# A mixture-of-experts kernel: GpSimd's order over the first four units, and where the shared expert's splits stand

**Profiler page.** How to read it: one execution, slowest core, us unless ns; L and a number is a source line. 1 busy time by engine, 2 the same in 40 slices (tenths; PEclk the granted TensorE clock), 3 DMA queues, 4 the chain that set the end, 5 groups by cost and what they waited for, 6 DMA issues and landing times.

```text
span 286.6 us, 4459 instructions
## 1 busy us (share of the span) xinstructions
PE 281.0 (98%) x1264; PEld 232.6 (81%) x1264; DVE 185.5 (65%) x261; ACT 117.7 (41%) x219; POOL 109.6 (38%) x75
## 2 busy tenths in 40 slices
PE   7999999999999999999999999999999999999995
PEld 7878878788888888888888888888888888888883
DVE  1778588866676567665756576666656666566553
ACT  2768545243434442334334433343344334443340
POOL 2000496433443344334443444344433443344330
PEclk9999999999999999999999999999999999999999
DMA  4621598454442334444333444444243444433004
GB/s 113 219 81 59 165 301 221 122 128 128 120 105 89 100 100 126 128 128 128 95 106 77 115 118 128 128 128 109 84 111 93 115 128 128 128 91 89 3 0 146
DMA packets 17696, 33.55 MB, mean 117 GB/s; under 512 B 2746, under 2 KB 8378, under 8 KB 17692
## 3 DMA queue, kind: packets, MB, share of 16 engines
q1 hardware_dynamic: 17644, 33.37, 41.4%
q0 software_dynamic: 48, 0.13, 0.2%
HBM read 32.18 MB, written 1.31 MB: 117 GB/s over the span
## 4 chain that ended last, share of the span: by engine, by line
PE 91%; DMA 3%; ACT 2%; DVE 1%; issue 1%; POOL 0%; SPq 0%; DVEq 0%; POOLq 0%
PE acc L649 10%; PE acc L651 10%; PE acc L650 10%; PE gate_ps L651 10%; PE gate_ps L650 10%; PE gate_ps L649 10%; PE up_ps L651 10%; PE up_ps L650 10%; PE up_ps L649 9%; PE acc L661 1%; DMA gathered<-in_cond_w,table_row 1%; DMA route_bc<-routing_dram 1%; DMA itok_sb<-in_itok 1%; DMA routing_dram<-route_t 1%; DVE inter_lo L517 1%
## 5 line engine op out<-in xcount | busy, mean ns | idle before, releaser
L313 POOL TENSOR_TENSOR inter<-inter,route_bc 128x512 f32<-128x512 f32 x64 | 104.6, 1637 | 164.3 <-DVE inter L511 134.8
L511 DVE TENSOR_TENSOR inter<-silu_sb,up_ps 128x512 f32<-128x512 f32 x64 | 44.0, 688 | 72.4 <-PE up_ps L651 69.1
L359 ACT ACTIVATE silu_sb<-gate_ps 128x512 f32<-128x512 f32 x64 | 38.2, 598 | 99.8 <-PE gate_ps L651 99.8
L517 DVE TENSOR_TENSOR inter_lo<-inter,inter_hi 128x512 fp32r<-128x512 f32 x64 | 76.2, 1193 | 0.2 <-ACT inter_hi L366 0.2
L649 PE MATMUL acc<-inter_hi,dp_hi 128*128 128x512 f32 x128 | 50.0, 391 | 0.1
L649 PE MATMUL gate_ps<-h_hi,gu_hi 128*128 128x512 f32 x128 | 50.0, 391 | 0.0
L649 PE MATMUL up_ps<-h_hi,gu_hi 128*128 128x512 f32 x128 | 49.9, 390 | 0.0
L651 PE MATMUL acc<-inter_hi,dp_lo 128*128 128x512 f32 x128 | 49.8, 389 | 0.0
L650 PE MATMUL acc<-inter_lo,dp_hi 128*128 128x512 f32 x128 | 49.8, 389 | 0.0
L651 PE MATMUL gate_ps<-h_hi,gu_lo 128*128 128x512 f32 x128 | 49.8, 389 | 0.0
L650 PE MATMUL gate_ps<-h_lo,gu_hi 128*128 128x512 f32 x128 | 49.8, 389 | 0.0
(11 more groups left out here) (79 smaller groups left out, 200.9 us busy)
## 6 DMA issues: line engine op xcount, KB each, us to landing
route_bc<-routing_dram SPq DMA_DIRECT2D x60, 256.0 KB, 3.9
gu_raw<-in_gu_w SPq DMA_DIRECT2D x32, 256.0 KB, 3.4
dp_raw<-in_dp_w SPq DMA_DIRECT2D x32, 128.0 KB, 2.1
x_sb<-in_x SPq DMA_DIRECT2D x2, 512.0 KB, 3.8
route_bc<-routing_dram SPq DMA_DIRECT2D x8, 128.0 KB, 2.9
xt_sb<-in_x_t SPq DMA_DIRECT2D x1, 1024.0 KB, 7.7
out_t<-out_sb SPq DMA_DIRECT2D x3, 256.0 KB, 2.0
routing_dram<-route_t SPq DMA_DIRECT2D x2, 130.0 KB
```

The lines of the kernel that those rows point to most:

```text
L313: pool.tensor_tensor(inter[:, j, :], inter[:, j, :], route_bc[:, s, half * HALF:(half + 1) * HALF], ALU.mult).then_inc(weighted, 1)
L359: act.activation(silu_sb[:, j % 2, :], gate_ps[:, j % 2, :], ACT.Silu).then_inc(silu_done, 1)
L511: dve.tensor_tensor(inter[:, j, :], silu_sb[:, j % 2, :], up_ps[:, j % 2, :], ALU.mult).then_inc(gated, 1)
L517: dve.tensor_tensor(inter_lo[:, j, :], inter[:, j, :], inter_hi[:, j, :].bitcast(f32), ALU.subtract).then_inc(inter_ready, 1)
```

**Timings so far.**

| what | value |
|---|---|
| median of 3 runs | 288.31 us (288.12 to 288.67) |
| the profiled execution, its own time | 288.17 us |
| its span | 286.6 us |
| TensorE matmul busy | 281.0 us (98%) |
| VectorE (DVE) busy | 185.5 us (65%) |
| ScalarE (ACT) busy | 117.7 us (41%) |
| GpSimd (POOL) busy | 109.6 us (38%) |
| first weighting, unit 0 | starts at 28.45, takes 1.29 us |
| route rows: six loads in a row from | 28.73 us (the first two are half 0 of pair 1) |
| route rows of half a token range, median from issue to landing | 2.9 us |
| first down product on TensorE | starts at 33.01 us |
| VectorE `gate` of iteration 2, unit 0 | starts at 51.02 us |
| VectorE idle ahead of the gates at 266.61 and 270.69 us (last iteration) | 1.09 and 1.36 us |

**Computes.**

```python
w = weights[conditions]; h = einsum('bct,bcd->bdt', x, w).reshape(1024, 256)
logits = h @ gate_w.T
topv, topi = top_k(logits, 8)
W = zeros((1024, 64)).at[arange(1024)[:, None], topi].set(softmax(topv))
gu = einsum('nh,eih->nei', h, gu_w)
gate, up = gu[..., :64], gu[..., 64:]
inter_w = silu(gate) * up * W[:, :, None]
out = einsum('nei,ehi->nh', inter_w, dp_w)
sh_out = (silu(h @ sh_gate_w.T) * (h @ sh_up_w.T)) @ sh_down_w.T
out = out + sigmoid(h @ sh_gate1_w.T) * sh_out
return x + out.reshape(x.shape)
```

**Modification.** GpSimd weights the units of iteration 0 in the order 0, 2, 1, 3 instead of 0, 1, 2, 3, and the last of them (unit 3) waits until VectorE has made the low part of unit 1. The waits on the count of weighted units are set to match. The shared expert's two high and low splits move, on ScalarE and VectorE, from the end of iteration 1 to the last iteration, one behind each of its first two units.

```diff
--- before.py
+++ after.py
@@ -32,6 +32,7 @@
 WARM_UP = 16
 UNITS = 2 * PAIRS
 LAG = 3
+FIRST_WEIGHTED = (0, 2, 1, 3)
 
 
 def adaln_moe_kernel(nc, x, x_t, itok, cond_w, router_w, gu_w, dp_w, sh_gu_w, sh_dp_w, out_t):
@@ -251,7 +252,10 @@
 
             def refill_route(i, s):
 
-                sp.wait_ge(weighted, i * 4 + (2 * s + 2))
+                if isinstance(i, int) and i == 0:
+                    sp.wait_ge(weighted, FIRST_WEIGHTED.index(2 * s + 1) + 1)
+                else:
+                    sp.wait_ge(weighted, i * 4 + (2 * s + 2))
                 load_route(i * 2 + (s + 2), s, slice(0, TOKENS), route_in[s])
 
             def refill_gu(i, s):
@@ -314,8 +318,10 @@
                                    route_bc[:, s, half * HALF:(half + 1) * HALF], ALU.mult
                                    ).then_inc(weighted, 1)
 
-            for j in range(SLOTS):
+            for j in FIRST_WEIGHTED[:-1]:
                 weight(0, j, True)
+            pool.wait_ge(inter_ready, 2)
+            weight(0, FIRST_WEIGHTED[-1], True)
             pool.wait_ge(sh_route_in, 16)
             for half in range(2):
                 pool.wait_ge(sh_gated, half + 1)
@@ -360,7 +366,10 @@
 
             def inter_split(i, j, first):
 
-                act.wait_ge(weighted, i * 4 + (j + 1))
+                if first:
+                    act.wait_ge(weighted, FIRST_WEIGHTED.index(j) + 1)
+                else:
+                    act.wait_ge(weighted, i * 4 + (j + 1))
                 if not first:
                     act.wait_ge(down_done, i * 4 + (j - 3))
                 act.activation(inter_hi[:, j % SLOTS, :], inter[:, j % SLOTS, :], ACT.Copy
@@ -447,13 +456,13 @@
             inter_split(0, 0, True)
             for j in range(SLOTS):
                 slot(1, j, first=True)
-            for half in range(2):
-                shared_inter_split(half)
             with act.Fori(2, PAIRS // 2 - 1) as i:
                 for j in range(SLOTS):
                     slot(i, j)
             for j in range(SLOTS):
                 slot(PAIRS // 2 - 1, j, end=True)
+                if j < 2:
+                    shared_inter_split(j)
             for j in range(SLOTS - LAG, SLOTS):
                 inter_split(PAIRS // 2 - 1, j, False)
 
```

**Forecast.** The prediction took TensorE to bound the kernel and subtracted its two stops, 288.31 - 0.38 - 0.33 = 287.6 us, with a range of 287.2 to 288.5 us.

**Outcome.** Run time stayed within half a per cent, down by 0.17%.

| | before | changed |
|---|---|---|
| median | 288.33 us (19 runs, 287.76 to 289.15) | 287.81 us (19 runs, 287.38 to 288.07) |
| span of the profiled execution | 286.6 us | 286.3 us |
| TensorE matmul busy | 281.0 us | 279.9 us |
| VectorE low part of the down weights (`dp_lo`), mean of 32 | 953 ns | 1031 ns |

The ratio is 0.9983 with a 95% interval of 0.9976 to 0.9990: the changed kernel is faster, by 0.5 us. Half a microsecond is less than the 0.71 us of the two stops that the change was priced by.

A forecast was written before the change was run, and what follows sets the result against it.

The forecast's parts named there:

- the two stops that the change was priced by: TensorE's late matmuls at 37.39 and 54.06 us, forecast to go for 0.38 and 0.33 us.
- the first stop: TensorE at the down product of unit 1, 37.39 instead of 37.13 us; forecast to go, gaining 0.38 us.
- the second stop: TensorE from 53.63 to 54.06 us, following the shared splits on VectorE; forecast to go, gaining about 0.33 us.
- the last iteration pays nothing back: Each moved shared split, 0.7 us, was to fit VectorE gaps of 1.09 and 1.36 us, costing nothing.
- unit 2 does not hold up the split of unit 0: GpSimd's unit 2 rows were to come after VectorE began its 32.06 us split, by only 0.1 to 0.2 us.
- The way to a slower kernel: Unit 2's weighting starts before VectorE's 32.06 us split, which takes 1.8 us; TensorE waits about a microsecond, ending at 288.7 us.
- slower by over 0.2%: Whole kernel: the forecast outcome of a time more than 0.2% longer, chance 0.09.
- the sum: Whole kernel: 288.31 less 0.38 and 0.33 us for TensorE's two removed stops gives 287.6 us.
- a gain over 0.2%: Whole kernel: the forecast outcome of a time more than 0.2% shorter, chance 0.56.
- the outcome given 0.35: Whole kernel: the forecast outcome of a time within 0.2% of the kernel before, chance 0.35.

**Why the prediction was right in its direction and too high in its gain.**

**The main cause.** The kernel is bound by TensorE, which issues a 512-column matmul every 0.23 us, and before the change broke that pace at 37.39 and 54.06 us, for 0.38 and 0.33 us. The change took both stops away and made a third, of 0.40 us, at 45.56. Ahead of it VectorE's subtraction for the down weights of iteration 1 (`dp_lo`) lasted 4.02 us beside GpSimd instead of 1.52, and the splits behind it came late. With a single wait that lets this subtraction run before GpSimd goes on, the stop vanished and the time went from 287.83 to 287.42 us. So the change is worth 0.93 us by the medians without the new stop, and 0.5 us with it, where 0.71 us were forecast.

**Right: the first stop, from GpSimd weighting units 2 and 3 beside VectorE's split of unit 1.** It was to go if unit 2 fills GpSimd's idle time and unit 3 waits. In the changed kernel that split took 0.69 us instead of 1.54 and the down product started at 37.11, on time; with the new order alone it started on time too (37.09), and in the old order with the moved splits alone the stop stayed.

**Right: the second stop, from the shared splits ahead of the gate of iteration 2.** With the moved splits alone nothing stopped at 54 (median 287.94 against 288.35 us, a gain whose interval just reaches zero); with the new order alone, shared splits in the old place, the stop was still there (54.02).

**Right: the last iteration pays nothing back.** The two shared splits take 0.68 and 0.69 us there, and VectorE still waits 0.37 and 0.64 us ahead of the gates behind them, where it waited 1.09 and 1.36 us before. TensorE has no stop there. Timeline of DVE in the changed kernel:

```profile
265.21 0.68 DVE L595 TENSOR_TENSOR sh_inter_parts<-sh_inter,sh_inter_parts 64x512 fp32r<-64x512 f32 x1
266.27 0.69 DVE L520 TENSOR_TENSOR inter<-silu_sb,up_ps 128x512 f32<-128x512 f32 x1 [0.37 <-PE up_ps L660]
...
269.02 0.69 DVE L595 TENSOR_TENSOR sh_inter_parts<-sh_inter,sh_inter_parts 64x512 fp32r<-64x512 f32 x1
270.35 0.69 DVE L520 TENSOR_TENSOR inter<-silu_sb,up_ps 128x512 f32<-128x512 f32 x1 [0.64 <-issue]
```

**Right, by a small margin: unit 2 does not hold up the split of unit 0.** The way to a slower kernel was that GpSimd starts unit 2 before VectorE starts that split, which would then take 1.8 us. GpSimd started at 32.26, VectorE at 32.07, 0.19 us apart. The time named for that case, 288.7 us, lies outside the stated range, which ends at 288.5, and is only 0.14% above 288.31, so the chance of "slower by over 0.2%" did not count it either.

**Wrong: the sum, 288.31 - 0.38 - 0.33 = 287.6 us, took it that nothing new would stop TensorE.** The first stop was followed only to its own end. TensorE without that stop wants the split of unit 3 0.43 us sooner, near 45.27 instead of 45.70. The reserve of the kernel before was 0.57 us (that split ended at 45.13), so 0.14 us were left. The delay of `dp_lo`, which ended at 43.70 instead of 41.74, made the split end at 45.50, 0.37 us later, and used them up. GpSimd's work behind the filled gap also came 0.54 us earlier (the shared multiplications at 37.91 instead of 38.45); that this is why `dp_lo` waited so long is not shown. What had to be added is +0.40 us: -0.38 - 0.33 + 0.40 = -0.31 us in the traces, where the spans differ by 0.3, against 0.52 us between the medians (0.3 to 0.7 by the interval). Left out of the sum, this term also made the chance of a gain over 0.2%, put at 0.56, look better than it was: the gain is 0.17% with an interval of 0.10 to 0.24%, so the outcome given 0.35 came.

**In part luck: that the sum missed by only 0.2 us.** The term left out is 0.40 us. It was half made up for by the two old stops, which are worth 0.93 us between the medians (0.55 to 1.18) and not 0.71. The 0.38 us of the first one were read from a single execution of the kernel before, which took 288.17 us, 0.16 less than the median; in the trace with the moved splits alone the same stop was 0.59 us. That it is usually larger than 0.38 us is likely, but two traces do not show it.

**Open.** Why VectorE's waiting subtraction lost two turns in a row in each trace of the new order, two in the one of the moved splits alone, and none in the one of the kernel before, where GpSimd also went straight from the shared multiplications to the next units. It is not the new order alone that brings it, since it came in the old order as well. That GpSimd's instructions were in its way is shown by the run with the extra wait; the rule by which a turn is given is not.

**What to carry to other kernels.**

When a stall is removed from the bounding engine, follow every later hand-over until the schedules meet again: that engine now asks for its next inputs earlier by what it gained, and a helper whose gap was filled arrives elsewhere earlier. Where VectorE and GpSimd both work on SBUF tiles, count GpSimd's unbroken stretches as well as its instructions: here a VectorE subtraction that waited in such a stretch was passed over twice. A short wait on GpSimd, which had time to spare, bought back 0.4 us here.

**What the runs showed of the hardware that was not expected.**

A VectorE subtraction that was already waiting when a GpSimd instruction ended did not always come next. A 128x256 one, which took 0.41 us where GpSimd was idle (the shared one at 31.74 in the changed kernel), lasted 4.02, 4.01 and 4.00 us in three traces, past two ends of GpSimd instructions, 3.37 us in a fourth and 1.52 us in the trace of the kernel before. GpSimd's own instructions took about 1.3 us in such a stretch, as alone (1.29 us), and 1.47 to 1.75 us where VectorE had its turn between them. It is a rare case: in the changed kernel's trace each of the other 125 such subtractions behind 28 us met at most one end of a GpSimd instruction, and none took over 1.8 us.
